# Attention by batch, with LN1 and routing of a finished batch in the next batch's slots

### What does this kernel compute?

```python
q, k, v = split(x @ w_qkv.T)                       # 16 heads of 128
q, k = rope(q), rope(k)
attn = softmax(q @ k.T / sqrt(128))                # 512 x 512 for each batch and head
x = layernorm(x + (attn @ v) @ w_out.T)            # LN1
logits = x @ gate_w.T                              # 32 experts in 8 groups
keep the 3 groups with the highest maximum, the logits of the others are set to 0
probs = softmax(logits); the 6 highest are picked, weights = 16 * probs
each expert takes its first 48 tokens, in the order of tokens: silu(x wg) * (x wu) @ wd, times the weight
moe = sum over the experts + shared expert (352 wide) on all tokens
x = layernorm(x + moe)                             # LN2
```

### What does the change do?

The slots now go batch by batch: 16 heads of batch 0, then of batch 1, and so on, all 64 unrolled. The weights of a pair are loaded and split for every batch, four times in all; DVE casts the high parts, POOL subtracts for the low parts. From the second batch on, slots 3 to 19 after a batch's end hold its sum, LN1 (with 1/sqrt by three Newton steps on DVE), transposes, gating, top-k and list rounds; the lists of a batch are merged with those of the batches before (`keep_list`). After the last slot only the last batch is left. ACT does all four divisions of the softmax, where DVE did two. acc and x hold two batches instead of four. The ring of expert weights has 7 places instead of 6, and the read-back of partial sums 2 stages instead of 4.

```diff
-STAGES = 4
+STAGES = 2
-RING = 6
+RING = 7
+SUM, TURN, LOGITS, TOP_K, KEYS = 3, 7, 9, 10, 13
...
+        def behind(s):
+            return s // PER_BATCH - 1, s % PER_BATCH
...
             # TensorE
+            def behind_start(s):
+                b, r = behind(s)
+                if r in (SUM, SUM + 1, TURN, TURN + 1, LOGITS, KEYS):
+                    pe.wait_ge(v_lo, s + 1)
+                if r in (SUM, SUM + 1):
+                    turn_sum(b, r - SUM)
+                if r in (TURN, TURN + 1):
+                    turn_x1(b, r - TURN)
+                if r == LOGITS:
+                    project_logits(b)
+                if r == KEYS:
+                    turn_keys(b)
...
+            def behind_end(s):
+                b, r = behind(s)
+                if r in (SUM, SUM + 1):
+                    pe.wait_ge(x1_raw, 2 * b + r - SUM + 1)
+                if r in (TURN, TURN + 1):
+                    pe.wait_ge(x1T_hi, 2 * b + r - TURN + 1)
+                if r == LOGITS:
+                    pe.wait_ge(logits_kept, b + 1)
+                if r == KEYS:
+                    pe.wait_ge(keys_kept, b + 1)
...
             # in slot(s): behind_start after mix(s - 2, 3), behind_end before project_y(s - 3)
             # ScalarE, slot(s)
                 if scoring:
+                    normalise(s, 0)
+                if s < HEADS:
+                    behind_work(s)
...
                     normalise(s, 1)
+                    exp(s, 3)
+                    normalise(s, 2)
...
             # VectorE
+            def invert_root(root, variance, y):
+                mark(nc.vector.tensor_scalar(root, variance, EPS, None, ALU.add))
+                settled()
+                mark(nc.vector.tensor_scalar(y.bitcast(I32), root.bitcast(I32), -0.5, ROOT_GUESS, ALU.mult, ALU.add))
+                settled()
+                for _ in range(3):
+                    # y = y * (1.5 - 0.5 * root * y * y), four instructions, each settled
...
+            def list_round(b, i):
+                source = left[(i - 1) % 2]
+                highest = chosen[b % 2][:, i * TOP:(i + 1) * TOP]
+                if i == CAP // TOP - 1:
+                    nc.vector.max(highest, source[:]).then_inc(chosen_done, 1)
+                else:
+                    mark(nc.vector.max(highest, source[:]))
+                    settled()
+                    mark(nc.vector.scalar_tensor_tensor(out=left[i % 2][:], in0=source[:], scalar=highest[:, TOP - 1:TOP],
+                                                        in1=source[:], op0=ALU.is_lt, op1=ALU.mult))
...
             # VectorE, slot(s)
-                if s % PER_PAIR == PER_PAIR - 2 and there(base, s + 2):
-                    split_wqk(base, s + 2, 1)
-                if s % PER_PAIR == PER_PAIR - 3 and there(base, s + 3):
-                    split_wqk(base, s + 3, 0)
+                if there(s + 3):
+                    split_wqk(s + 3)
...
+                if there(s - 2):
+                    split_wo(s - 2)
+                if s % 2 and there(s + 1):
+                    split_wv(s + 1)
+                behind_early(s)
...
-                    normalise(base, s, 0)
-                    row_max(base, s, 2)
...
-                    normalise(base, s, 2)
+                behind_late(s)
...
             # after the slots: VectorE, the last batch alone
+            for j in range(2):
+                stats_x1(B - 1, j)
+            moments_x1(B - 1)
+            for j in range(2):
+                split_x1T_last(j)
+            join_logits(B - 1)
+            group_maxima(B - 1)
+            keep_groups()
+            mask_experts()
...
```

More of the change, by code:

```diff
@@ L109, in layer @@
         std, rstd, shift = [sb(n, [P, TILES]) for n in ("std", "rstd", "shift")]
+        logits, masked, expd, over, same, upto, picked, key = [
+            sb(n, [P, QT, E]) for n in ("logits", "masked", "expd", "over", "same", "upto", "picked", "key")]
+        group_max, group_kept, g_over, g_same, g_upto = [
+            sb(n, [P, QT, GROUPS]) for n in ("group_max", "group_kept", "g_over", "g_same", "g_upto")]
+        g_top, top = [sb(n, [P, QT, TOP]) for n in ("g_top", "top")]
+        g_n_over, n_over, total, inv_total = [sb(n, [P, QT]) for n in ("g_n_over", "n_over", "total", "inv_total")]
+        squared = sb("squared", [P, QT])
+        warm = sb("warm", [P, 1])
+        weight = sb("weight", [P, TILES, E])
+        left = [sb(f"left{i}", [E, CAP + S]) for i in range(2)]
+        chosen = [sb(f"chosen{i}", [E, ROWS]) for i in range(2)]
         attention_only = ExitStack()
@@ L133, in layer @@
         scope[0] = ctx
+        wsg = pair_of("wsg", [P, DC, 2 * SH])
+        wsd = pair_of("wsd", [P, len(SH_CHUNKS), D])
+        passed = sb("passed", [P, STAGES, 2, 2 * D])
+        x1T_last = pair_of("x1T_last", [P, DC, S])
         sh_gate, sh_up = [[sb(f"sh_{n}{i}", [P, S]) for i in range(2)] for n in ("gate", "up")]
         sh = pair_of("sh", [P, len(SH_CHUNKS), S])
[L136 to L146, removed]
         found = sb("found", [P, DUOS])
@@ L253, in couple, with tiles_of, x1T, x1_bank @@
             return slice(2 * k * P, 2 * (k + 1) * P), slice(2 * k, 2 * (k + 1))
[L255 to L264, removed]
+        def tiles_of(b):
+            return slice(b * QT, (b + 1) * QT)
+        def x1T(b, part):
+            return x1T_last[part][:] if b == B - 1 else x1T_before[part][:, :, b * S:(b + 1) * S]
+        def x1_bank(b, j):
+            return ps_x1[j] if b == B - 1 else ps_vy
+        def behind(s):
+            return s // PER_BATCH - 1, s % PER_BATCH
         @block.sync
@@ L283, in _ @@
             sp.dma_start(wsd_raw[:], wsd_in).then_inc(wsd_loaded, 16)
[L285 to L296, removed]
+            for g in range(2, B * PAIRS + 2):
+                if g < B * PAIRS:
+                    sp.wait_ge(wqk_lo, 2 * g)
+                    sp.dma_start(wqk_raw[:], wqk_in[g % PAIRS]).then_inc(wqk_in_s, 16)
+                    sp.wait_ge(wv_lo, g)
+                    sp.dma_start(wv_raw[:], wv_in[g % PAIRS]).then_inc(wv_in_s, 16)
+                if g > 2:
+                    sp.wait_ge(wo_lo, 2 * (g - 2))
+                    sp.dma_start(wo_raw[:], wo_in[(g - 2) % PAIRS]).then_inc(wo_in_s, 16)
+                if 3 <= g < 3 + CLEARINGS:
+                    sp.wait_ge(zeroed, 1)
+                    r = (g - 3) * ZERO_ROWS * P
+                    sp.dma_start(sums[r:r + ZERO_ROWS * P, :].rearrange("(p a) d -> p (a d)", a=ZERO_ROWS),
+                                 x1[:, 0:ZERO_ROWS, :].rearrange("p a d -> p (a d)")).then_inc(cleared, 16)
+                b, p = g // PAIRS, g % PAIRS
+                if p == 5 and 1 <= b < B - 1:
+                    load_x(b + 1)
+                if p == 0 and 1 < b < B:
+                    keep_x1(b - 2)
+                if p == 2 and 1 < b < B:
+                    keep_weight(b - 2)
+            keep_x1(B - 2)
+            keep_weight(B - 2)
             sp.wait_ge(y_added, HEADS)
@@ L301, in load_experts @@
                 sp.dma_start(wd[n % RING][:], wd_in[n]).then_inc(w_loaded[n % RING], 16)
-            for n in range(RING_EARLY):
+            for n in range(2):
                 load_experts(n)
[L306 to L309, removed]
+            keep_x1(B - 1)
+            for n in range(2, RING):
                 load_experts(n)
-            sp.wait_ge(weighted, 1)
-            sp.dma_start(rows[:, :, D:XW], weight[:]).then_inc(weight_tabled, 16)
+            keep_weight(B - 1)
             for n in range(RING, DUOS):
@@ L357, in project_qk, with project_v @@
                     mm.then_inc(qk_proj, 1)
[L359 to L364, removed]
+            def project_v(m):
+                n, half = half_at(m)
+                b = n // PER_BATCH
+                await_(pe, y_added, m - 3)
+                if half == 0:
+                    pe.wait_ge(wv_lo, n // 2 + 1)
                 for j in range(2):
-                    t0 = b * S + (2 * half + j) * P
+                    rows = slice((2 * half + j) * P, (2 * half + j + 1) * P)
                     k = 0
@@ new lines, in behind_end, with slot @@
+            def behind_end(s):
+                b, r = behind(s)
+                if b < 0:
+                    return
+                if r in (SUM, SUM + 1):
[6 more added lines that the diff above has]
+                    pe.wait_ge(keys_kept, b + 1)
+            def slot(s):
+                scoring, projecting, mixing = there(s), there(s + 2), there(s - 1)
+                if scoring:
+                    score(s, 0)
+                if projecting:
+                    project_qk(s + 2, 0)
+                if there(s - 2):
+                    mix(s - 2, 3)
+                if s < HEADS:
+                    behind_start(s)
+                if mixing:
+                    turn(s - 1, 0)
+                if scoring:
+                    score(s, 1)
+                if projecting:
+                    project_qk(s + 2, 1)
+                if mixing:
```

(310 more changed lines are left out.)

860 lines of the change are left out of this document (368 added, 492 removed).

### Where does the old version spend its time?

How to read it: one execution, slowest core, us unless ns; L and a number is a source line. 1 busy time by engine, 2 the same in 40 slices (tenths; PEclk the granted TensorE clock), 3 DMA queues, 4 the chain that set the end, 5 groups by cost and what they waited for, 6 DMA issues and landing times.

```text
span 1046.7 us, 15987 instructions
## 1 busy us (share of the span) xinstructions
PE 963.1 (92%) x5260; PEld 790.4 (76%) x5260; DVE 770.6 (74%) x1543; ACT 672.4 (64%) x1294; POOL 585.8 (56%) x282
## 2 busy tenths in 40 slices
PE   3899999999999999999999999999999988889930
PEld 2688888888888888888888888888888867656520
DVE  4787877787777777777877787778778757863256
ACT  2577777777777777777777777777777656323313
POOL 4376656665666566656665666566656520255624
PEclk9899999999999999999999999999999998999975
DMA  6036100000000000000000000000000007228977
GB/s 220 1 128 245 31 1 11 0 30 0 10 0 30 0 11 0 30 0 10 0 30 0 10 0 30 0 10 0 0 0 0 1 1 248 82 56 252 255 194 240
DMA packets 28125, 56.70 MB, mean 54 GB/s; under 512 B 4417, under 2 KB 18753, under 8 KB 27201
## 3 DMA queue, kind: packets, MB, share of 16 engines
q1 hardware_dynamic: 25024, 51.89, 14.8%
q0 software_dynamic: 3072, 4.46, 2.2%
HBM read 41.13 MB, written 15.20 MB: 54 GB/s over the span
## 4 chain that ended last, share of the span: by engine, by line
PE 81%; DVE 8%; DMA 5%; ACT 2%; issue 2%; POOL 1%; SPq 0%; ACTq 0%; POOLq 0%; DVEq 0%
PE ps_o L425 17%; PE ps_qk L353 17%; PE ps_s L403 16%; PE ps_t L414 11%; PE ps_vy L392 8%; PE ps_vy L370 8%; DMA sums<-ey,add_row 4%; PE ps_qk L578 1%; DMA acc<-in_xT 1%; PE ps_t L638 1%; POOL xg L1355 1%; DVE left L1116 1%; DVE qk_cos L913 1%; DVE routed L1248 1%; ACT x L767 0%
## 5 line engine op out<-in xcount | busy, mean ns | idle before, releaser
L1276 POOL TENSOR_TENSOR qk_rot<-qk_rot,rope 128x1024 f32<-128x1024 f32 x62 | 155.4, 2507 | 192.1 <-ACT qk_rot L713 192.1
L688 ACT ACTIVATE prob<-ps_s,neg_max 128x512 f32<-128x512 f32 x256 | 177.1, 692 | 71.3 <-DVE neg_max L887 71.2
L1272 POOL TENSOR_TENSOR qk_lo<-qk_rot,qk_hi 128x1024 fp32r<-128x1024 f32 x62 | 148.9, 2401 | 83.4 <-DVE qk_hi L918 83.4
L704 ACT CAST pT_hi<-ps_t 128x512 fp32r<-128x512 f32 x256 | 151.2, 591 | 46.1 <-PE ps_o L425 30.2
L900 DVE TENSOR_TENSOR pT_lo<-ps_t,pT_hi 128x512 fp32r<-128x512 f32 x256 | 170.5, 684 | 10.3 <-ACT pT_hi L704 3.6
L887 DVE TENSOR_REDUCE neg_max<-ps_s 128x1 f32<-128x512 f32 x256 | 174.7, 683 | 0.5 <-PE ps_s L403 0.5
L1278 POOL TENSOR_TENSOR qk_rot<-qk_rot,qk_cos 128x1024 f32<-128x1024 f32 x62 | 157.4, 2539 | 4.9
L414 PE MATMUL ps_t<-consts,prob 128*128 128x128 f32 x1024 | 154.1, 273 | 5.3 <-issue 2.5
L414 PEld LDWEIGHTS ps_t<-consts,prob 128*128 128x128 f32 x1024 | 125.3, 140 | 33.7 <-issue 5.6
L353 PE MATMUL ps_qk<-x_hi,wqk_lo 128*128 128x512 f32 x256 | 103.1, 403 | 14.7 <-DVE x_lo L900 11.2
L403 PE MATMUL ps_s<-qk_hi,qk_lo 128*128 128x512 f32 x256 | 111.9, 437 | 5.0 <-DVE qk_lo L900 3.8
(11 more groups left out here) (203 smaller groups left out, 2085.5 us busy)
## 6 DMA issues: line engine op xcount, KB each, us to landing
sums<-x SPq DMA_DIRECT2D x6, 1408.0 KB, 13.8
wgu<-in_wgu SPq DMA_DIRECT2D x12, 704.0 KB
wd<-in_wd SPq DMA_DIRECT2D x16, 352.0 KB
wqk_raw<-in_wqk SPq DMA_DIRECT2D x8, 512.0 KB, 3.3
passed<-sums SPq DMA_DIRECT2D x16, 256.0 KB, 5.1
routed<-sums SPq DMA_DIRECT2D x16, 256.0 KB, 5.8
acc<-in_wgu SPq DMA_DIRECT2D x4, 704.0 KB
acc<-in_xT SPq DMA_DIRECT2D x4, 512.0 KB, 11.1
```

Source lines behind the costliest of these rows:

```text
L688: nc.scalar.activation(prob[n % 2][:, i, :], ps_s[i % 2][:], ACT.Exp, bias=neg_max[:, n % 2, i:i + 1], accum_out=row_sum[:, n % 2, i:i + 1 ...
L704: nc.scalar.copy(pT[j % 2][0][:], ps_t[j % 2][:]).then_inc(pT_hi, 1)
L1272: return nc.gpsimd.tensor_tensor(out, whole, hi.bitcast(F32), ALU.subtract)
L1276: nc.gpsimd.tensor_tensor(qk_rot[:], qk_rot[:], rope[:, 1], ALU.mult).then_inc(qk_sined, 1)
```

### How long did it take before?

| what | value |
|---|---|
| time, median of 3 runs | 1048.89 us (1048.68 to 1051.5) |
| the profiled execution: time, span | 1048.54 us, 1046.7 us |
| busy share of the span: PE, DVE, ACT, POOL | 92%, 74%, 64%, 56% |
| chain that ended last: PE, DVE, DMA | 81%, 8%, 5% |
| first and last start of an expert's up product | 935.9 and 1000.1 us |
| read-back of the first set of partial sums (`passed`), issue to landing, median | 5.1 us |
| the first and last issue of that read-back | 1003.5 and 1015.3 us |

### What did the forecast say?

The prediction took TensorE as the limit in the head slots, with a serial routing chain after them. 1048.9 - 26 - 5 + 10 + 8 + 3 = 1039, stated as 1036 us since the waits may be high; range 1014 to 1056.

### Faster or slower?

The edit cost 13.2% of the run time.

The changed kernel takes 1187.97 us (median of 4 runs, 1186.45 to 1192.95); the kernel before took 1049.61 us beside it. The ratio is 1.1324, with an interval of 1.1286 to 1.1362: slower by 13%, where 1036 us and a gain were forecast. The profiled execution has a span of 1184.6 us.

A forecast was written before the change was run, and what follows sets the result against it.

The forecast's parts named there:

- TensorE sets the length of a slot: Head slots: TensorE is the limit, busy for all of 200.00 us from 400 to 600 us; a slot takes 12.9 us.
- VectorE gains casts of 0.42 us: Head slots: VectorE gains casts of 0.42 us for 512 columns and loses two multiplications of 0.48 us per slot.
- All waits in the slots together cost about 8 us: Head slots: waits add about 8 us in all, the least sure term, which may be high.
- 10 us of TensorE's own work for the routing: Head slots: transposes and gating of three batches add about 10 us to TensorE, already full there.
- a projection's wait for the shared bank: Head slots: a projection waits until ScalarE has emptied the shared bank; most of the 8 us of waits.
- The strongest argument for a loss: ScalarE and VectorE, almost full, lengthen 64 slots by 0.5 us each; tail returns 20 us: 1059 us; slower 0.20.
- The tail gives back 26 us: After the heads: only one batch's routing stays, so the first expert starts at about 910 us, 26 us earlier.
- The 40 us forecast from there to the gather: After the heads: the last batch's sum, LN1, gating, top-k and lists take 40 us to the gather.
- the shorter ring for the partial sums: End of the kernel: two stages in place of four for the partial sums cost about 3 us.
- The start and the loop's exit give back 5 us: Unrolling saves 2.29 us at the loop's exit; three batches of x splits leave the start, about 3 us.

### Why was the prediction wrong?

The main cause: in the head slots GpSimd is busy for some 63% of the time with subtractions and rotations of 0.7 to 2.4 us, and a VectorE instruction that reads two tensors in SBUF, or a cast or scaling from SBUF to SBUF, is held until the GpSimd instruction under way has ended. The change put about 0.9 us of such casts of weights per slot, and all of the top-k of three batches, into those slots. The cast of wqk alone took 1.42 us there on average, in place of 0.42 us. This is shown, not only argued. With the weights' casts merely moved to a place where GpSimd's result is awaited anyway, the kernel went from 1.1324 times the time of the kernel before to 1.1014 times, and the calm slots from 13.66 and 14.0 us to 12.92 us. With the top-k steps besides exchanged for about as many maxima and sums that read one tensor, it came to 1.0337. These two make up 0.0987 of the 0.1324, three quarters of the loss. TensorE's granted clock fell as well where it idled (0.96 from 400 to 600 us, 1.00 before); what that alone cost was not separated.

The Trainium skill's page "SBUF — State Buffer", section "Who interferes with whom", says that VectorE and GpSimd share one pair of SBUF ports as an exclusive lock: copies, casts and scalings can take both ports in their two-port modes, an instruction with two SBUF inputs contends with a GpSimd instruction that reads SBUF, and whoever issues first holds the pair for the whole instruction. The trace agrees: a 128x128 sum of two tensors took 2.43 us, and 0.29 us when GpSimd left it alone; the held casts of wqk ended 0.28 to 0.30 us after GpSimd's instruction; and eight GpSimd additions that began under a VectorE step with two inputs took 2.77 to 2.78 us, where their median is 2.41.

Point by point, each step of the forecast first:

- TensorE sets the length of a slot: true before (12.93 us, busy for all of it), false after. The calm slots became a loop through VectorE, ScalarE and GpSimd without TensorE, of 13.66 to 14.0 us.
- VectorE gains casts of 0.42 us: mis-sized, and this is the step that failed first. The cast of wqk took 1.42 us, since it was begun beside GpSimd's 2.40 us for the low part of q and k. The 0.42 us had been read where GpSimd was idle.
- All waits in the slots together cost about 8 us, beside 10 us of TensorE's own work for the routing: the waits were mis-sized by far. The three largest waits of TensorE in the trace, for VectorE's low part of the transposed softmax and for ScalarE's division, add up to 89 us, and the heads ended 146.6 us later. None of the three is a projection's wait for the shared bank, where most of the 8 us was forecast. VectorE spent 133 us on LN1 and routing in the slots, of which about 57 us were over what the same instructions took after the slots, where some were held too.
- The strongest argument for a loss was VectorE and ScalarE being almost full, for 1059 us. The direction was right, the mechanism not: neither was full (from 400 to 600 us VectorE 87%, ScalarE 68%). And ScalarE's divisions were no harm: with two of four back on VectorE the kernel took 1.1871 times as long as the kernel before, since those, too, were then held (0.84 us on average in place of 0.48).
- LN1 in the slots was not priced apart. With the weights' casts moved and the top-k left out the kernel still takes 1.03 times as long as before. In each later batch the slot with the 14 tiny steps for LN1's root takes 18 to 19 us and some six others 13.3 to 14.4 us, together 10 to 11 us per batch over slots of 12.93 us. One of the six, of 14.4 us, splits the next batch's x; it is as long in the first batch, without LN1. This was read from the trace of that run, and not tried by itself.
- The tail gives back 26 us: mis-sized, it gave back 8.7 us. The first expert's product starts 52.6 us after the last head's output product, in place of 69.1: 16.5 us earlier, not 26. The 40 us forecast from there to the gather came near (43.6 us), but the 26 us left no room for the way from the gather to the product, 7.6 us before and 9.1 us after: with the 7.6 us the forecast of 40 us gives about 21 us. From the first expert's product to the last one's it takes 69.7 us in place of 64.2; why was not tried. From there to the end it takes 48.9 us in place of 46.6: the shorter ring for the partial sums, priced at 3 us, fits in that.
- The start and the loop's exit give back 5 us: not seen at the start, where the fifth head's product with the cosines begins at 61.8 us, in place of 58.8.

### What carries over to other kernels?

Before work is moved into "idle" time of VectorE, look at what GpSimd runs at that moment: a step's duration is only good for the sum if it was read beside the same neighbour. Casts, scalings and two-input steps on SBUF tensors go where GpSimd is idle or where its result is awaited anyway; steps with an input in PSUM, and maxima or sums along one tensor, can go beside it. When slots all grow by the same amount and TensorE starts to idle, look for a loop between the other engines, and sum its links from the timelines. A held instruction stands in the profile as a long one with nothing before it (the cast: 1.42 us, 0.0 us idle before), so a table of waits and the chain do not name what held it.

### What did the runs show that was not expected?

- The width of a held step matters less than its being held: top-k steps on a quarter of the columns saved 19 us of the 75 us that they cost.
- A 128x4 instruction can be held as well: the first addition of LN1's root took 1.86 us in the slots and 0.17 us after them.
- In the changed kernel VectorE paid nearly all of it: GpSimd's rotation product stayed at 2.387 to 2.415 us, and eight of its 62 rotation additions took 2.77 to 2.78 us, about 3 us in all. In the kernel before, where VectorE's division often began just ahead of it, the same product took 2.51 us on average.
